# Cross attention: value products one pair later and alternating between batches, output products two pairs later, projections in another order

## The diff under test

The value products of a pair move into the next slot, and go from batch to batch instead of through one batch first. The output side (`turn_out`, `output`, the add to X) follows two slots behind. VectorE takes the next scores before that add, and finishes a pair last in the slot. ScalarE copies the turned output before the turned probabilities. The projections of the next chunk go K in slot 0, Q at its end, V in slot 1, and the two turns of V in slots 2 and 3.

```diff
             slot(0, 0, 0, 0, False)
+            slot(0, 0, 1, 1, False)
             with eng.Fori(0, NC // R - 1) as i:
-                for k in range(1, R * PPC + 1):
+                for k in range(2, R * PPC + 2):
...
                 def values(c, r, p):
                     n = c * PPC + p
                     pe.wait_ge(tcopy, n + 2)
                     pe.wait_ge(added, n + 1)
-                    if p == 0:
-                        pe.wait_ge(vcopy, c * 2 + 3)
-                    for b in range(2):
-                        for j in range(NH // 2):
+                    if p % 2 == 0:
+                        pe.wait_ge(vcopy, c * 2 + (p // 2 + 2))
+                    for j in range(NH // 2):
+                        for b in range(2):
                             ins = pe.matmul(bank_o[b * S:(b + 1) * S, j * VW:(j + 1) * VW],
                                             pT[:, p % 2, j, b * S:(b + 1) * S], vd[:, r, 2 * p + b, j, :], start=True, stop=True)
                     ins.then_inc(pv, 1)
...
-                def slot(c, r, p, first, last):                      # TensorE
-                    before, q = c * PPC + (p - 1), (p - 1) % 2
+                def slot(c, r, p, past, last):
+                    before, q = c * PPC + (p - 2), p % 2
                     turn_probs(c, p)
-                    if not first:
+                    if past == 2:
                         turn_out(before, q)
                     if more:
                         scores(*ahead)
-                    if not first:
+                    if past == 2:
                         output(before, q)
                     if not last:
-                        if p < 3:
-                            project(c + 1, p)
+                        if p == 0:
+                            project(c + 1, 0)
+                        elif p == 1:
+                            project(c + 1, 2)
                         else:
-                            turn_v(c + 1, 1 - r, 0)
-                    values(c, r, p)
-                    if not last and p == 3:
-                        turn_v(c + 1, 1 - r, 1)
+                            turn_v(c + 1, 1 - r, p - 2)
+                    if past:
+                        if p:
+                            values(c, r, p - 1)
+                        else:
+                            values(c - 1, 1 - r, PPC - 1)
+                    if not last and p == 0:
+                        project(c + 1, 1)
...
-                def slot(c, r, p, first, last):                      # ScalarE
-                    probs_copy(c * PPC + p, p % 2)
-                    if not first:
-                        output_copy(c * PPC + (p - 1), (p - 1) % 2)
+                def slot(c, r, p, past, last):
+                    if not last and p == 1:
+                        take_q(c + 1, 1 - r)
+                    if past == 2:
+                        output_copy(c * PPC + (p - 2), p % 2)
+                    probs_copy(c * PPC + p, p % 2)
                     if not last or p + 1 < PPC:
                         probs(c * PPC + (p + 1), (p + 1) % 2)
                     if not last:
-                        if p < 3:
-                            (take_k, take_q, take_v)[p](c + 1, 1 - r)
+                        if p < 2:
+                            (take_k, take_v)[p](c + 1, 1 - r)
                         else:
-                            for q in range(2):
-                                spread_v(c + 1, 1 - r, q)
+                            spread_v(c + 1, 1 - r, p - 2)
...
-                def slot(c, r, p, first, last):                      # VectorE
-                    if not first:
-                        if p == 1:
-                            ve.wait_ge(based, c + 1)
-                        add(c * PPC + (p - 1))
+                def slot(c, r, p, past, last):
                     more = not last or p + LEAD < PPC
                     if more:
                         take_scores(c * PPC + (p + LEAD), p % 2)
                     if p == 0 and not last:
                         mask(c + 1, 1 - r)
-                    finish(c * PPC + p, p % 2)
+                    if past == 2:
+                        if p == 2:
+                            ve.wait_ge(based, c + 1)
+                        add(c * PPC + (p - 2))
                     if more:
                         largest(c * PPC + (p + LEAD), p % 2)
+                    if past:
+                        finish(c * PPC + (p - 1), (p - 1) % 2)
```

More of the change, by code:

```diff
@@ L748, in run @@
         def run(eng, slot):
-            slot(0, 0, 0, True, False)
+            slot(0, 0, 0, 0, False)
+            slot(0, 0, 1, 1, False)
             with eng.Fori(0, NC // R - 1) as i:
-                for k in range(1, R * PPC + 1):
-                    slot(i * R + k // PPC, k // PPC % R, k % PPC, False, False)
-            for k in range(1, R * PPC):
-                slot(NC - R + k // PPC, k // PPC % R, k % PPC, False, k // PPC == R - 1)
+                for k in range(2, R * PPC + 2):
+                    slot(i * R + k // PPC, k // PPC % R, k % PPC, 2, False)
+            for k in range(2, R * PPC):
+                slot(NC - R + k // PPC, k // PPC % R, k % PPC, 2, k // PPC == R - 1)
         with nc.Block() as block:
@@ L897, in _ @@
                 run(pe, slot)
+                turn_out(NC * PPC - 2, 0)
+                output(NC * PPC - 2, 0)
+                values(NC - 1, 1, PPC - 1)
                 turn_out(NC * PPC - 1, 1)
@@ L961, in _ @@
                 run(act, slot)
+                output_copy(NC * PPC - 2, 0)
                 output_copy(NC * PPC - 1, 1)
@@ L996, in add, with slot @@
                     ve.tensor_tensor(x, x, bank_o[:, F_AT:F_AT + D], ALU.add).then_inc(added, 1)
-                def slot(c, r, p, first, last):
-                    if not first:
-                        if p == 1:
-                            ve.wait_ge(based, c + 1)
-                        add(c * PPC + (p - 1))
+                def slot(c, r, p, past, last):
                     more = not last or p + LEAD < PPC
@@ L1016, in _ @@
                 run(ve, slot)
-                ve.wait_ge(outp, NC * PPC)
-                x = g.X[:, NT - 1, :]
-                ve.tensor_tensor(x, x, bank_o[:, F_AT:F_AT + D], ALU.add).then_inc(added, 1)
+                add(NC * PPC - 2)
+                finish(NC * PPC - 1, 1)
+                add(NC * PPC - 1)
 GATES = 4
```

## The program it belongs to

```python
Q = (query @ Wq + bq).reshape(B, S, 16, 8)      # query = layernorm(x)
K = (ctx @ Wk + bk).reshape(B, S, 16, 8)
V = (ctx @ Wv + bv).reshape(B, S, 16, 8)
scores = einsum('bqhd,bkhd->bhqk', Q, K) / sqrt(8) + bias
scores = where(mask, -inf, scores)
attn = softmax(scores, -1)
out = einsum('bhqk,bkhd->bqhd', attn, V).reshape(B, S, 128)
x = x + (out @ Wo + bo)
```

## The kernel as it stood

| | value |
|---|---|
| time, median of 3 runs | 1827.67 us |
| the profiled execution: time, and its span | 1832.29 us, 1831.0 us |
| granted TensorE clock, mean of the span | 0.817 |
| TensorE matmuls busy | 1242.7 us (68%) |
| VectorE busy | 1163.8 us (64%) |
| GpSimd busy | 804.0 us (44%) |
| ScalarE busy | 715.7 us (39%) |
| scores taken over by VectorE (L971), first and last of 32 | at 647.1 and 834.8 us |
| one taking of the scores (L971), one add to X (L996) | 1217 ns, 287 ns |
| the same instructions of a slot in the steady part: one chunk | 24.0 us |

### Profiler output for the unedited kernel

How to read it: one execution, slowest core, us unless ns; L and a number is a source line. 1 busy time by engine, 2 the same in 40 slices (tenths; PEclk the granted TensorE clock), 3 DMA queues, 4 the chain that set the end, 5 groups by cost and what they waited for, 6 DMA issues and landing times. The chain is left out here.

```text
span 1831.0 us, 24929 instructions
## 1 busy us (share of the span) xinstructions
PE 1242.7 (68%) x6390; PEld 758.7 (41%) x6413; DVE 1163.8 (64%) x2457; ACT 715.7 (39%) x1687; POOL 804.0 (44%) x710
## 2 busy tenths in 40 slices
PE   3688888788888589997339915999997286210770
PEld 1122222222224356665316613787874145210550
DVE  7679999999996545554303345666666967670232
ACT  2546555556553245552013303665663053000330
POOL 5049888889884235552340062323333701006006
PEclk9798999999999669995559957899987587555895
DMA  4000000000000100002411110000000203001213
GB/s 143 0 1 0 0 0 0 0 0 0 0 0 0 64 1 1 0 0 62 166 47 51 46 42 9 1 1 0 0 1 1 46 1 97 12 0 46 62 57 92
DMA packets 50206, 48.20 MB, mean 26 GB/s; under 512 B 5730, under 2 KB 46434, under 8 KB 48994
## 3 DMA queue, kind: packets, MB, share of 16 engines
q1 hardware_dynamic: 46050, 39.11, 6.8%
q0 software_dynamic: 4096, 8.40, 1.5%
HBM read 30.31 MB, written 17.17 MB: 26 GB/s over the span
## 5 line engine op out<-in xcount | busy, mean ns | idle before, releaser
L604 POOL TENSOR_TENSOR rec_hc<-rec_hst,rec_cb 128x1024 f32<-128x1024 f32 x128 | 301.7, 2357 | 58.3 <-DVE rec_hst L559 57.8
L559 DVE TENSOR_TENSOR_SCAN rec_hst<-ps,rec_u 128x1024 f32<-128x1024 f32 x128 | 291.7, 2279 | 0.3 <-POOL rec_u L595 0.3
L496 PE MATMUL ps<-rec_hc,wts 128*128 128x512 f32 x512 | 267.7, 647 | 16.5 <-DVE scan_xs L566 13.7
L515 ACT ACTIVATE ps<-scan_delta,scan_negA 128x504 f32 x256 | 164.9, 676 | 173.0 <-DVE rec_hst L559 173.0
L1152 PE MATMUL ps<-lstm_h,wts 128*128 (+1 forms) x1024 | 144.5, 289 | 12.3 <-DVE lstm_h L1340 11.8
L1152 PEld LDWEIGHTS ps<-lstm_h,wts 128*128 128x128 f32 x1024 | 135.1, 204 | 27.6 <-issue 14.0
L496 PEld LDWEIGHTS ps<-rec_hc,wts 128*128 128x128 f32 x512 | 95.3, 202 | 121.1 <-issue 82.5
L546 DVE TENSOR_TENSOR rec_u<-rec_dx,ps 128x768 f32<-128x768 f32 (+1 forms) x128 | 123.1, 962 | 3.3 <-PE ps L482 1.8
L197 POOL TENSOR_TENSOR n_rstd<-n_a,neghalf 128x8 f32<-128x8 f32 x24 | 40.6, 1690 | 170.2 <-DVE n_a L153 170.2
L231 PE MATMUL ps<-wts,n_xr 128*128 128x128 f32 x128 | 34.3, 434 | 117.9 <-DVE n_xr L175 87.7
L1099 POOL TENSOR_TENSOR rw_raw<-rw_kept,rw_xz 128x128 f32<-128x128 f32 (+1 forms) x80 | 32.0, 400 | 173.2 <-DVE rw_xz L1333 173.2
(11 more groups left out here) (338 smaller groups left out, 2975.6 us busy)
## 6 DMA issues: line engine op xcount, KB each, us to landing
places<-zero SPq DMA_DIRECT2D x20, 256.0 KB, 3.8
sw_w<-in_w SPq DMA_DIRECT2D x2, 2048.0 KB
se_xr<-places SPq DMA_DIRECT2D x43, 64.0 KB, 1.8
ee_xr<-places SPq DMA_DIRECT2D x43, 64.0 KB, 1.8
place_results<-se_y SPq DMA_DIRECT2D x40, 64.0 KB, 1.5
place_results<-ee_y SPq DMA_DIRECT2D x40, 64.0 KB, 1.6
wts<-in_packed SPq DMA_DIRECT2D x1, 2382.0 KB, 10.8
X<-in_x SPq DMA_DIRECT2D x4, 512.0 KB, 6.1
```

The source lines that it names most:

```text
L496: ins = pe.matmul(bank_y[h], g.ident, hc[:, n % LR, h * CH:(h + 1) * CH], start=(n == 0), stop=(n == NS - 1))
L515: ins = act.activation(later(dec[n % SR][:, h, :]), later(delta[:, h, bass.ts(c, CH)]), ACT.Exp, scale=negA[:, h * NS + n:h * NS + n + 1])
L559: ve.tensor_tensor_scan(hst[:, n % LR, :], dec[n % SR].rearrange("p h t -> p (h t)"), u[:, n % LR, :], 0.0, ALU.mult, ALU.add).then_inc(hr ...
L604: pool.tensor_tensor(three(hc[:, n % LR, :]), three(hst[:, n % LR, :]), over_h(cb[:, n % LR, :]), ALU.mult).then_inc(hcready, 1)
```

## A guess before measuring

It took the attention pairs to be bound by TensorE's order of work. Slots of 4.95 us made a chunk of 21.0 us instead of 24.00; 3.0 us x 8 = 24 us, less start and end, gave 1806 us (1788 to 1832).

## On the chip

The edit saved 1.5% of the run time.

The kernel after takes 1797.91 us (median of 4 runs, 1795.43 to 1805.46), the kernel before 1826.15 us beside it (4 runs). The ratio is 0.985, with a 95% interval of 0.9815 to 0.9885: 28 us faster. The profiled execution spans 1794.1 us, against 1831.0 us.

A forecast was written before the change was run, and what follows sets the result against it.

The forecast's parts named there:

- The main cause: Value products of a pair, on TensorE in each slot: alternating batches should cut them from about 1.76 us to 1.1 us.
- The reason given for it: Value products use one half of the columns at 55 ns per instruction; score instructions alternating between tiles take 43 ns.
- The fourth slot: Its second turn of V waits 0.70 us for ScalarE, then runs at about half clock; some 2.3 us per chunk.
- a removed wait of 0.25 us: In an ordinary slot, the output product's wait of 0.25 us for ScalarE's copy was to go.
- a new wait for the add: In each slot the add stands behind taking the scores: 1.22 us of taking, then 0.29 us of add.
- The mis-sized term: Slot before its value products: 1.44 us to the scores, 0.69 us scores, 1.22 us taking, 0.29 us add, 0.2 us between.
- Slot 0: First slot of a chunk: 0.25 us of mask and 0.95 us of projection on top of an ordinary slot.
- The strongest way to the slower side: TensorE idles about 1 us per slot, clock low for half the stage, some 7 us per slot: 1850 us; slower 0.19.

## Review

### Why the prediction was right, and where its terms were off

**The main cause was named and sized rightly.** The kernel became faster because the value products of a pair take 1.05 us instead of 1.76 us of TensorE's time, and they stand on its path in each of 32 slots. The prediction took 1.1 us for them. The stage, the 31 slots from the first to the last taking of the scores by VectorE, took 187.7 us before and 155.8 us after. With the loops of the value products swapped alone, it took 167.9 us and the kernel 0.9871 of its time before; the whole change gives 0.985. With the whole new order but without this swap, the kernel was 1.0055 of before, not faster.

**Part of that gain comes through the clock, which the prediction did not count for the value products.** With everything else as in the kernel after, the swap shortens the mean chunk from 24.36 to 20.10 us. A chunk of the unswapped kernel in which the clock stays at 1.00 lasts 23.0 us, so 2.9 us are the products themselves. The other 1.4 us are stretches at half clock, 4.0 us per chunk without the swap and none with it. Over the whole stage TensorE was at half clock for 47.7 us before and for 15.1 us after. At half the work in that time, an estimate, up to 16 of the 31.9 us hang on the clock. Some of that is chance: the clock first rose 18.4 us into the stage in the trace of before and 15.1 us in that of after, but 11 us in all seven other kernels.

**The reason given for it was half right.** The prediction argued from the score products that matmuls that alternate between tiles of the array run at a higher rate. The value products did run faster, 1.05 us per pair instead of 1.76, but the score products were no evidence for it: by the code they do all of one batch and then all of the other, each in four blocks of 32 rows, and in the trace of before they start eight at 741.36 us and eight at 741.62 us. So they change batch once, where the value products now change 15 times. And strict alternation is not what is needed. The weight loads of one batch come every 58 ns (two for each matmul). Wherever loads of the other batch stood within four places in the order, in the four orders tried, those of the two batches went side by side, at 29 ns on average. Batches in runs of two matmuls (four loads) cost nothing (1.05 us per pair, a stage of 154.3 us), runs of four took 1.32 us, and the runs of eight of the kernel before 1.76 us. The windows agree: 12 matmuls touch a stretch of 0.15 us with alternation, 6 without. The prediction put this down to the columns, and no run shows that.

**The fourth slot was read rightly, at too high a price.** The prediction put about 2.3 us per chunk on the second turn of V, which waited 0.70 us for ScalarE and was followed by work at half clock. With the order of projections changed alone, the mean chunk fell by 1.7 us, from 23.91 to 22.23 us, and the clock of a chunk rose from 0.93 to 1.00. The stretch at half clock, 3.4 us per chunk before, explains 1.7 us by itself. That one wait is not what the clock hangs on, though. With the alternation alone, the wait grew to 1.40 us or more in each of seven chunks, and the clock fell around five of them and not around the other two. In the new order without alternation, that wait was gone and the clock still fell in several chunks. What it hangs on stays open.

**The two large pieces do not quite add.** Alone they shortened the mean chunk by 2.1 and 1.7 us, together by 3.3 us. In the stage they took 19.8 and 15.7 us out alone, 35.5 us in sum, and 28.9 us together; part of that gap is the late rise of the clock in the trace of before, which both single gains count. By the times (0.9871 and 0.9945 alone, 0.984 together) no loss can be told from the noise. In the traces the reason is plain: with TensorE's work shorter, its path has waits for ScalarE again, 0.39 us for an exponential and 0.82 us for the copy of K in one chunk, and its idle time in a mean chunk is 2.8 us instead of 1.7 us with the order of projections alone.

**The later slots of the value and output products were on the whole neutral.** The prediction counted a removed wait of 0.25 us against a new wait for the add. In the kernel after, TensorE idles 0.35 to 0.82 us for that add in every slot of a chunk. Without the later slots, but with the other two parts, the mean chunk was 20.59 us against 20.10 us, and the ratios to before were 0.984 and 0.985. So these edits, most of the diff, brought some 3 to 4 us in the stage and nothing that shows in the time.

**The mis-sized term** is the length of a slot apart from its value products. The prediction summed 3.84 us for it. Measured from the turn of probabilities to the value products it is 3.71 us (721.10 to 724.81). Score products start 1.35 us after the turn, not 1.44, and VectorE starts the add 1.14 us after it starts taking the scores, not 1.22. With 1.05 us for the value products instead of 1.1, an ordinary slot takes 4.65 to 4.85 us, not 4.95. Slot 0 takes 1.2 us more than the others, as forecast. A chunk is 20.04 us instead of the forecast 21.0, so the stage gave 31.9 us where 24 us had been summed. The time fell by 28 us to 1797.91 us, against a forecast of 1806 us in a range of 1788 to 1832 us. The four runs of the kernel after spread over 10 us, so that the total came within 8 us proves less than the terms do.

**The strongest way to the slower side did not come true in the kernel after.** It had TensorE idling about 1 us per slot, the clock falling for half of the stage, and 1850 us for the kernel. TensorE idles 2.54 us in a chunk of 20.04 us, more than the 2.00 us of 24.00 before, and its clock stays at 1.00 through the steady part. The price did not follow from its own terms: 16 slots of 7 us and 16 of the forecast 4.95 us are 191 us, about what the attention pairs took before. But it was a real danger: the same order with the value products batch by batch does lose the clock (0.93 in a chunk of 24.11 us) and took 1840 us.

### What to carry to other kernels

Where small matmuls of two batches stand one batch behind the other, and each batch writes its own half of the PSUM partitions as here, try mixing the batches in the order of issue. In this kernel runs of one and of two matmuls took 1.05 us per pair, runs of four 1.32 us and runs of eight 1.76 us; the swap of two loops alone took the kernel to 0.9871 of its time, and the whole change to 0.985. Read the rate from the trace: in the kernel before, the gaps of 58 ns that shrink to 25 to 33 ns around the one change of batch already showed what mixing would give. Look at the granted clock of the stage as well: stretches at half clock were worth 1.4 us per chunk here beside 2.9 us of the products themselves, and with the order of projections alone they were, by the estimate of half the work in 3.4 us, the whole 1.7 us of the gain. When a change has several parts, try the cheapest alone, and don't add up gains that were measured alone, because a shorter path meets the waits that it used to hide.

### What was not expected of the hardware

- The value products of two batches went side by side over a short distance in program order. One change of batch gave 7 gaps of 25 to 33 ns among gaps of 58 ns, and each of three changes gave 7 of 26 to 33 ns in the kernel with runs of four.
- The granted clock did not follow TensorE's idle time. It stayed at 1.00 with 2.54 us idle in 20.04 us (after), and was 0.93 with 2.00 us idle in 24.00 us (before). In the steady part of before, where it fell once per chunk, TensorE never idled for longer than 0.70 us at a time; in the kernel after, where it did not fall, single waits reached 0.91 us. TensorE's busy time did not order them either: the clock was 1.00 with 17.50 of 20.04 us busy (after) and with 20.54 of 22.25 us (order of projections alone), and 0.93 with 22.00 of 24.00 us (before). What the clock goes by is left open.
- Stages that were not changed moved too. Outside the attention stage the profiled spans were 1643.3 us before, 1638.3 us after, 1635.9 us with the alternation alone and 1655.5 us with the new order without alternation, so differences of some us in a total can't be put down to an edit without looking at its stage.
